# Attention's write moved ahead of two reads, and output product and FFN one step forward, in a gated cross-attention block

**Trace summary.** One profiled execution on the slowest core, in us unless ns is written; L12 is line 12 of the kernel. 1 busy time (PEld: TensorE's weight loads), 2 busy tenths in 40 slices (PEclk: granted clock), 3 DMA queues, 4 the chain that ended last, 5 costly groups with the idle time before them and its releaser, 6 DMA issues.

```text
span 244.3 us, 7577 instructions
## 1 busy us (share of the span) xinstructions
PE 223.5 (91%) x2870; PEld 182.9 (75%) x2870; DVE 170.4 (70%) x444; ACT 94.0 (38%) x186; POOL 134.6 (55%) x283
## 2 busy tenths in 40 slices
PE   3798975999999999999999999999999999988773
PEld 2576864787888888888888888888888788775542
DVE  7785225269755966886688687766567888878772
ACT  3255762344544443344444343443333232321110
POOL 8698835233451686566456655352344646457761
PEclk9999997799999999999999999999999999999997
DMA  6789999955799889669795798669756552513511
GB/s 206 242 242 264 294 308 300 220 126 153 211 263 290 223 234 272 172 171 239 207 231 138 232 304 209 191 182 278 178 138 168 179 151 110 129 39 123 146 43 64
DMA packets 89060, 48.09 MB, mean 197 GB/s; under 512 B 71232, under 2 KB 84928, under 8 KB 89024
## 3 DMA queue, kind: packets, MB, share of 16 engines
q1 hardware_dynamic: 38528, 34.49, 47.4%
q10 hardware_dynamic: 50496, 13.11, 24.0%
HBM read 26.61 MB, written 20.97 MB: 195 GB/s over the span
## 4 chain that ended last, share of the span: by engine, by line
PE 78%; DVE 6%; POOL 4%; ACT 4%; issue 3%; DMA 2%; SPq 1%; ACTq 0%; POOLq 0%; DVEq 0%
PE p_proj L897 26%; PE p_score L842 14%; PE p_value L874 13%; PE p_out L965 7%; PE p_ffn L983 5%; PE p_tr L926 5%; PE p_tx L950 4%; PE p_tx L855 4%; DMA attn_t<-in_L_xattn_wv_w 2%; DVE x_t L759 2%; ACT x_t L581 2%; DVE bias_col L663 1%; POOL rstd L447 1%; POOL x1n L456 1%; ACT nat L555 1%
## 5 line engine op out<-in xcount | busy, mean ns | idle before, releaser
L595 ACT ACTIVATE probs_t<-p_tx,half_bias 128x256 f32<-128x256 f32 x64 | 27.0, 475 | 49.9 <-PE p_tx L855 49.9
L842 PE MATMUL p_score<-k_z,q_z 128*32 128x64 f32 x1024 | 37.0, 297 | 2.7 <-DVE xc_t L723 2.7
L555 ACT ACTIVATE nat<-p_proj,bias_col 128x512 f32<-128x512 f32 x48 | 33.6, 701 | 10.8 <-ACT nat L555 5.6
L874 PE MATMUL p_value<-v_z,probs_t 128*32 128x68 f32 x1024 | 36.5, 295 | 0.5 <-ACT probs_t L595 0.5
L445 POOL TENSOR_SCALAR var<-mv 128x1 f32<-128x1 f32 x32 | 7.2, 226 | 51.6 <-DVE mv L784 51.3
L842 PEld LDWEIGHTS p_score<-k_z,q_z 128*32 128x32 f32 x1024 | 28.6, 143 | 8.4 <-issue 5.4
L581 ACT ACTIVATE x_t<-p_tx 128x256 fp32r<-128x256 f32 x32 | 12.3, 384 | 56.5 <-PE p_tx L950 56.5
L965 PE MATMUL p_out<-wo_t,attn_in 128*128 128x256 f32 x128 | 33.1, 381 | 0.2 <-DMA attn_in<-scratch_attn 0.2
L874 PEld LDWEIGHTS p_value<-v_z,probs_t 128*32 128x32 f32 x1024 | 30.4, 126 | 1.1 <-ACT probs_t L595 0.7
L897 PE MATMUL p_proj<-xc_t,wk_t 128*128 128x512 f32 x96 | 29.8, 452 | 0.7 <-DVE xc_t L717 0.7
L730 DVE SCALAR_TENSOR_TENSOR x_all<-p_ffn,scal,x_all 128x256 f32<-128x256 f32 x32 | 15.0, 469 | 18.7 <-PE p_ffn L983 18.7
(11 more groups left out here) (99 smaller groups left out, 368.0 us busy)
## 6 DMA issues: line engine op xcount, KB each, us to landing
scratch_k<-nat ACTq DMA_DIRECT2D x16, 256.0 KB, 5.2
scratch_v<-nat ACTq DMA_DIRECT2D x16, 256.0 KB, 3.7
k_z<-scratch_k SPq DMA_DIRECT2D x64, 64.0 KB, 2.5
scratch_q<-nat ACTq DMA_DIRECT2D x16, 256.0 KB, 3.2
v_z<-scratch_v SPq DMA_DIRECT2D x32, 128.0 KB, 3.2
q_z<-scratch_q SPq DMA_DIRECT2D x16, 256.0 KB, 4.3
scratch_attn<-attn_t SPq DMA_DIRECT2D x8, 512.0 KB, 4.6
attn_in<-scratch_attn SPq DMA_DIRECT2D x16, 256.0 KB, 3.4
```

What stands on the lines that cost most here:

```text
L555: act.activation(to, src, ACT.Identity, bias=bias_col[:, c:c + 1]).then_inc(nat_ready, 1)
L595: act.activation(probs_t[:, e % 2, :, half, :], p_turn.rearrange("p (k i) -> p k i", i=HEADS), ACT.Exp, bias=half_bias[:, half:half + 1]). ...
L842: last = pe.matmul(cols[32 * sq:32 * sq + 32, s2, sl, :, :], q_z[:, g % 2, :, :, :].rearrange("p a i r -> p (a i) r")[:, :, r], k_z[:, g % ...
L874: last = pe.matmul(cells[32 * sq:32 * sq + 32, s2, a, :, :], probs_t[:, v % 2, 8 * s2 + 2 * sq + a, :, :].rearrange("p x i -> p (x i)"), v ...
```

**Old kernel.**

| what | value |
|---|---|
| time, median of three runs (lowest to highest) | 244.88 us (244.32 to 246.25) |
| the profiled execution: its own time, its span | 246.04 us, 244.3 us |
| TensorE matmul busy | 223.5 us (91%) |
| VectorE, GpSimd, ScalarE busy | 170.4 us (70%), 134.6 us (55%), 94.0 us (38%) |
| mean granted TensorE clock | 0.979 |
| one step behind the last projection (starts of the scores at 209.22 and 213.53) | 4.31 us |
| SyncE's waits for attention's write to land | 33.4 us in 8 waits, the longest 6.7 us |
| chain that ended last, by engine | PE 78%, DVE 6%, POOL 4%, ACT 4%, issue 3%, DMA 2% |

**Reference program.**

```python
def _L0_xattn_ref(query, key, value, ...):      # 16 heads of 16
    q, k, v = _linear(query, wq_w, wq_b), _linear(key, wk_w, wk_b), _linear(value, wv_w, wv_b)  # each by heads
    scores = jnp.einsum('bhid,bhjd->bhij', q, k) * scale
    weights = jax.nn.softmax(scores, axis=-1)
    out = jnp.einsum('bhij,bhjd->bhid', weights, v)
    return _linear(out, fo_w, fo_b)
x = x + jnp.tanh(g_xattn[0]) * _L0_xattn_ref(_layernorm(x), ctx_1024, ctx_1024, ...)
x = x + jnp.tanh(g_ffn[0]) * _L0_ffn_ref(_layernorm(x), L0_ffn_weight)   # one product with a ternary weight
```

**Change tried.** The lags of the output product, x1's transposes and the FFN fall by one step each. SyncE issues attention's write ahead of the reads of values and queries in the step that has both. Loads of x are issued three steps ahead, not two, and GpSimd's addition of the bias is kept in the step it was in.

```diff
-LAG = dict(ln1=0, turn=1, project=5, score=13, value=14, out=20, x1t=22, ffn=22)
+LAG = dict(ln1=0, turn=1, project=5, score=13, value=14, out=19, x1t=21, ffn=21)
...
-AHEAD = 2
+AHEAD = 3
...
                 if n >= 2 * GROUP and n % GROUP == 3 and n // GROUP < NG:
                     read_k(n // GROUP)
+                if 0 <= a < NT and a % GROUP == GROUP - 1:
+                    write_attn(a // GROUP)
                 if n >= 3 * GROUP and n % GROUP == 0 and n // GROUP <= NG:
                     read_v(n // GROUP - 1)
                     read_q(n // GROUP - 1)
-                if 0 <= a < NT and a % GROUP == GROUP - 1:
-                    write_attn(a // GROUP)
...
-                o = s + 5 - LAG["out"]
+                o = s + 4 - LAG["out"]
                 if 0 <= o < NT:
                     add_bias(o)
```

**After the run.** The edit cost 3.7% of the run time.

The changed kernel takes 254.18 us (median of four runs, 252.90 to 256.46), against 245.02 us of the kernel before on the same chip: 3.7% slower, ratio 1.0368 with a 95% interval of 1.0328 to 1.0409. The profiled execution has a span of 252.4 us against 244.3, so 8.1 us of the difference can be read in it.

What follows compares the result with a forecast made beforehand. TensorE was taken to bound the loop, busy 223.5 of 244.3 us. 244.9 + 1.7 for moved work - 0.4 at the end gave about 246.2, and 0.3 for late waits made 246.5 us; range 244.7 to 248.8 us.

Steps and rivals of the forecast that it cites:

- What bounds the loop: Loop: TensorE bounds it, busy 223.5 of 244.3 us with almost no gap between matmuls; the change removes no matmul.
- The moved work: Ahead of the last values: one step's output product, transposes and FFN, 2.18 us busy, make them about 1.7 us later.
- The tail up to the last group's arrival: Last values at 218.38 to output product at 227.81: the 9.4 us stay, one step fewer fills them, TensorE waits longer.
- The end behind the arrival: Last group's output product to the span's end: 16.5 us remain, less 0.4 us as GpSimd will have caught up.
- I add 0.3 us for this: Late 4.3 us steps: attention's arrival is tight for the output product; 0.3 us added, giving 246.5 us.
- the sum of 12.0: Late steps: turning about 4 us, write 4.6 and read 3.4 make 12.0 us, against the output product due at 10.9.
- its slow case: Wait of about 1.1 us, and as much again from reads between write and read-back, on two groups: about 249 us.
- its 246.2 us: Whole kernel before the late groups' wait: 244.9 + 1.7 - 0.4, about 246.2 us.
- The first group was taken as safe among the long steps: Long steps with projections: the write's new place lets a group's attention arrive before its earlier use.

**Why the prediction was wrong.**

The forecast was 246.5 us, within a range of 244.7 to 248.8 us; the kernel took 254.18 us. The main cause is that attention's read-back is now issued behind the reads of values and queries and lands late, and the output product, moved one step forward, waits for it inside the loop: 1.7 us at the first group and 3.2 us at the sixth. With those reads moved behind the read-back and all else as changed, both waits were gone and the kernel took 248.97 us, where the kernel before took 246.32 us on the same chip: a ratio of 1.0079 in place of 1.0368.

- **What bounds the loop, and that the change takes no work out of it: right.** TensorE's busy time went from 223.5 to 224.7 us.
- **The moved work, forecast as 1.7 us: right.** It measured 1.8 us between the timelines of the two kernels, and 1.5 us where the reads were moved behind the read-back and the loop's waits were gone.
- **The tail up to the last group's arrival would stay, as TensorE merely waits longer: right.** From the last values to that group's first output product it is 9.4 us in both kernels; the wait in it grew from 0.2 to 2.9 us.
- **The end behind the arrival would be 0.4 us shorter: wrong, it was 1.4 us longer.** The wait of 2.92 us was taken for idle time that costs nothing. Behind it the granted clock was 0.50, the 1.2 GHz level, for 3.5 us, and the first output product took 2.08 us where 1.03 is usual. When matmuls filled the wait, the product took 1.03 us again and the end its 16.4 us. The size varies: with the reads moved behind the read-back the last wait was 2.87 us, the clock behind it 0.57 for 4 us, and the end 0.5 us longer than before. The Trainium skill, TensorE: Matmul & The Clock Gate, section "What's actually happening", gives the same two levels of the clock, 1.2 and 2.4 GHz; the trace agrees, with 0.50 and 1.00.
- **"I add 0.3 us for this", the wait of the late groups: the step that failed.** The time to turn, write and read back was summed as 12.0 us against a due time of 10.9, and the wait of 1.1 us that this leaves was entered as 0.3 us without a reason. In the loop TensorE waited 4.9 us. The sum used the landings of the kernel before, 4.6 and 3.4 us. But the change alters those very landings: the reads that had delayed the write now delay the read-back. By the medians of all groups the write fell to 3.0 us and the read-back rose to 6.0, 9.0 us together where it was 8.0. In the sixth group attention was used 14.3 us into the step, 2.3 us above the sum of 12.0: 3.9 us to the issue of the write, 3.0 to its landing, 0.8 until SyncE came to the read-back, and 6.6 to the product. The sum was short for the kernel before as well, which took 14.6 us there and had 0.6 us to spare, so taking a step of 4.3 us away could not be nearly free. The prediction did name the reads between write and read-back, but only in its slow case, as two groups at 2.2 us each. That is 4.4 us, near the 4.9 measured, though at a late group and the first one; added to its 246.2 us it makes 250.6, not the 249 that it gives, and lies above its range.
- **The first group was taken as safe among the long steps: wrong.** TensorE waited 1.7 us for it; its read-back took 6.1 to 7.5 us to land.
- **That the write's new place brings attention earlier: true in part.** With the new lags and the write in its old place the kernel had a ratio of 1.0490 to the kernel before, so the place is worth about 1.2%. At the sixth group, in the late steps that the forecast called tight, it gained nothing: the wait was 3.1 us without it and 3.2 with it. With the old lags and the new place the kernel took 245.93 us, no different from before (ratio 0.9986).

On the queue: in the sixth group the read-back landed 5.4 us after its issue with 1 MB of reads issued just ahead of it, and in 3.2 us in the kernel where they came behind it. The Trainium skill, DMA: Bandwidth & Descriptors, section "Queues, rings and completion order", says that "on each SDMA engine descriptors are consumed in ring order"; the trace agrees with it, with these two numbers. That it is the ring and not the load on the memory was not separated here; in the first group the later half of the read-back took 6.4 us even with the reads behind it, against 7.5 with them ahead.

**What to carry to other kernels.**

When a pipeline is tightened by a step, time the whole way of the data through memory, from the last producer to the first use, in the order in which the new program issues it; a transfer's landing time in the old trace belongs to what stood ahead of it then. Moving the write ahead of the bulk reads took the ratio here from 1.0490 to 1.0368; moving the read-back ahead of them too took it to 1.0079. And work pulled out of a tail that waits for a transfer saved nothing here: it came ahead of the last values, and the wait that it left cost clock as well. So even with the loop's waits gone, the change did not pay.

**What the runs showed of the hardware.**

TensorE's granted clock fell behind some waits of 1.7 to 3.2 us and not behind others. In the changed kernel it was 0.50 in the 3.5 us behind 2.92 us of idle, 0.77 in the first 2.3 us behind 3.17 us and 0.61 in the 3 us after those, and 1.00 behind the first group's wait of 1.72 us; in the kernel whose last wait was filled with matmuls it was 0.52 in the 2.3 us behind the first group's wait of 1.73 us. With the reads moved behind the read-back it was 0.57 from 230 to 234 us, behind a wait of 2.87 us that ended at 229.58. Why one wait costs it and another does not stays open.
